# Attention maxima carried by transfers instead of a TensorE turn, a rotating bank for the sum, and value products spread evenly

**Profile.** How to read it: one execution, slowest core, us unless ns; L and a number is a source line. 1 busy time by engine, 2 the same in 40 slices (tenths; PEclk the granted TensorE clock), 3 DMA queues, 4 the chain that set the end, 5 groups by cost and what they waited for, 6 DMA issues and landing times. The chain is left out here.

```text
span 3008.0 us, 66231 instructions
## 1 busy us (share of the span) xinstructions
PE 2902.7 (97%) x27008; PEld 1266.9 (42%) x27008; DVE 2647.6 (88%) x2644; ACT 2399.2 (80%) x4488; POOL 481.8 (16%) x494
## 2 busy tenths in 40 slices
PE   8877999999999999999999999999999999999997
PEld 5533333333334333433344343333334333335665
DVE  1167899999999999999999999999999999984776
ACT  2215899998999999999999999999999888895443
POOL 2101111111111111111111111111111111003443
PEclk9988999999999999999999999999999999999999
DMA  6473433333332333223333333333333233223441
GB/s 200 158 251 124 111 98 99 99 99 98 98 97 93 96 97 96 90 94 95 96 94 95 96 96 99 99 99 99 99 97 97 92 97 97 85 65 125 135 124 57
DMA packets 203572, 318.48 MB, mean 106 GB/s; under 512 B 24400, under 2 KB 135632, under 8 KB 194800
## 3 DMA queue, kind: packets, MB, share of 16 engines
q1 hardware_dynamic: 203280, 314.40, 33.5%
HBM read 203.69 MB, written 110.10 MB: 104 GB/s over the span
## 5 line engine op out<-in xcount | busy, mean ns | idle before, releaser
L639 DVE TENSOR_REDUCE b_chunk_max<-pair 128x1 f32<-128x1024 f32 x2048 | 2416.0, 1220 | 84.2 <-PE pair L493 74.3
L604 ACT ACTIVATE b_probs<-pair 128x512 f32<-128x512 f32 x4096 | 2191.3, 596 | 269.1 <-PE pair L520 265.7
L520 PE MATMUL pair<-b_q,b_k 54*128 54x512 f32 x4096 | 1347.9, 553 | 34.2 <-issue 18.6
L532 PE MATMUL pair<-b_probs,b_v 128*32 128x256 f32 x16384 | 1297.1, 391 | 0.0
L493 PE MATMUL pair<-b_k,b_q 54*128 54x512 bf16 x4096 | 799.3, 387 | 2.0 <-DVE b_chunk_max L639 1.1
L520 PEld LDWEIGHTS pair<-b_q,b_k 54*128 54x128 f32 x4096 | 627.8, 190 | 136.9 <-ACT b_probs L604 71.6
L532 PEld LDWEIGHTS pair<-b_probs,b_v 128*32 128x32 f32 x16384 | 329.2, 108 | 556.0 <-issue 523.3
L493 PEld LDWEIGHTS pair<-b_k,b_q 54*128 54x128 bf16 x4096 | 196.6, 93 | 824.0 <-issue 783.9
L687 POOL TENSOR_TENSOR b_neg_parts<-b_neg_max,b_zeros 128x16 fp32r<-128x16 f32 x64 | 14.3, 223 | 2202.6 <-DVE b_neg_max L633 2202.6
L245 DVE TENSOR_TENSOR a_v<-pair,a_bv_rows 128x256 f32<-128x256 f32 x64 | 23.9, 419 | 138.6 <-PE pair L203 81.6
L1059 ACT ACTIVATE b_probs<-pair,c_b_col 128x512 f32<-128x512 f32 x128 | 77.5, 687 | 61.4 <-PE pair L1020 60.2
(11 more groups left out here) (54 smaller groups left out, 918.2 us busy)
## 6 DMA issues: line engine op xcount, KB each, us to landing
fine_parts<-b_fine SPq DMA_DIRECT2D x64, 512.0 KB, 14.1
b_k<-fine_parts SPq DMA_DIRECT2D x128, 256.0 KB
rows<-a_full SPq DMA_DIRECT2D x16, 1024.0 KB
v_rows<-a_v SPq DMA_DIRECT2D x4, 4096.0 KB, 15.3
b_row<-rows SPq DMA_DIRECT2D x64, 256.0 KB, 14.1
coarse_parts<-b_coarse SPq DMA_DIRECT2D x64, 256.0 KB, 10.7
b_q<-coarse_parts SPq DMA_DIRECT2D x128, 128.0 KB
b_k<-coarse_parts SPq DMA_DIRECT2D x128, 128.0 KB
```

The costliest lines, as they stand in the source:

```text
L520: nc.tensor.matmul(scores2[slot % XB], exact(k2[par][a:a + R2, t * P:(t + 1) * P]), exact(q2[par][a:a + R2, j // 2 * N:(j // 2 + 1) * N]), ...
L532: last = nc.tensor.matmul(out_ps[32 * j:32 * j + VW, half * VH:(half + 1) * VH], v2[head % 2][:, t * VW:(t + 1) * VW], probs[:, t % PR, j ...
L604: nc.scalar.activation(probs[:, t % PR, j * N:(j + 1) * N], scores2[slot_of(head, b) % XB], ACT.Exp).then_inc(slot_read, 1)
L639: nc.vector.tensor_reduce(chunk_max[head % 2][:, c:c + 1], scores1[c % 2][:, :], AX.X, ALU.max).then_inc(chunk_read, 1)
```

**Timings so far.**

| what | us |
|---|---|
| median of 3 runs (3008.57 to 3009.19) | 3009.18 |
| the profiled execution, its own time | 3009.84 |
| its span | 3008.0 |
| TensorE matmul (PE) busy | 2902.7 (97%) |
| VectorE (DVE) busy | 2647.6 (88%) |
| ScalarE (ACT) busy | 2399.2 (80%) |
| GpSimd (POOL) busy | 481.8 (16%) |
| granted TensorE clock, mean | 0.989 |
| DMA queue of the kernel, share of 16 engines | 33.5% |

**Computes.**

```python
Q = (x @ Wq + bq).reshape(B, S, H, Hd)
K = (x @ Wk + bk).reshape(B, S, H, Hd)
V = (x @ Wv + bv).reshape(B, S, H, Hd)
scores = jnp.einsum('bqhd,bkhd->bhqk', Q, K) * scale
scores = scores + _alibi_bias(S, H, x.dtype)[None]
attn = jax.nn.softmax(scores, axis=-1)
out = jnp.einsum('bhqk,bkhd->bqhd', attn, V).reshape(B, S, D)
x = _layernorm(x + (out @ Wo + bo))
P = jnp.einsum('bsd,dr->bsr', x, U1)
H = jax.nn.gelu(jnp.einsum('bsr,rf->bsf', P, V1) + b1)
Q = jnp.einsum('bsf,fr->bsr', H, U2)
x = _layernorm(x + jnp.einsum('bsr,rd->bsd', Q, V2) + b2)
```

**Patch.**

- The maxima's parts are stored to DRAM as they lie (128 queries by 32) and read back by four transfers whose source has single elements 32 apart, in the place of the TensorE turn and ScalarE's copy. The identity for the turn goes away.
- Four banks go round for the blocks and the sum; the sum takes the bank that has been free longest at each head's fifth half step, and the bank of the head before joins the ring when it has been copied out.
- The last value products of a head are done one half in each half step; ScalarE copies the sum one half step later.
- Pass 1 runs 8 steps ahead of pass 2 instead of 4; its first 48 chunks are done among the projections of the third and fourth batches (before: 40, all in the fourth), and the first transfers are put in another order.
- ScalarE waits for a free tile of probabilities once in two steps.

```diff
-SKEW = 4
+SKEW = 8
+PAIRS_IN_VALUES = {2: (0, 2, 4, 6), 3: (0, 2, 4, 6)}
-TURN_AT = 13 * NB + 2
 FIRST = 2 * SKEW
...
-    scores2 = [pairs[2 + i // 2][:, i % 2 * N:(i % 2 + 1) * N] for i in range(XB)]
-    out_ps = pairs[3][:, N:2 * N]
+    banks = [pairs[2 + i // 2][:, i % 2 * N:(i % 2 + 1) * N] for i in range(XB + 1)]
...
+    def share_banks():
+
+        bank_of, freed_by, out_bank, out_freed_by = {}, {}, {0: XB}, {}
+        free = [(i, None) for i in range(XB)]
+        for head in range(BH):
+            for half_step in range(2 * NT):
+                if head > 0 and half_step == 2 * LAG - 1:
+                    free.append((out_bank[head - 1], ("copy", head - 1)))
+                if head > 0 and half_step == 2 * LAG:
+                    out_bank[head], out_freed_by[head] = free.pop(0)
+                for b in (2 * half_step, 2 * half_step + 1):
+                    bank_of[head, b], freed_by[head, b] = free.pop(0)
+                    free.append((bank_of[head, b], ("block", head * BLOCKS + b)))
+        return bank_of, freed_by, out_bank, out_freed_by
...
+    def early_pair(b, tile, group):
+
+        places = [(2, i, None) for i in range(1, QK, 2)] + [(2, None, i) for i in PAIRS_IN_VALUES[2]]
+        places += [(3, i, None) for i in range(1, QK, 2)] + [(3, None, i) for i in PAIRS_IN_VALUES[3]]
+        if (b, tile, group) not in places:
+            return []
+        n = 2 * places.index((b, tile, group))
+        return [divmod(n, CH), divmod(n + 1, CH)]
...
                 def load_max(head):
 
-                    sp.wait_ge(slot_read, read(turn_slot(head)))
+                    sp.wait_ge(max_split, head + 1)
+                    sp.dma_start(maxima[head], neg_parts[head % 2][:, :]).then_inc(max_stored, 16)
+                    sp.wait_ge(max_stored, 16 * (head + 1))
                     for j in range(NB):
                         a = j % 2 * 64
                         sp.dma_start(q2[head % 2][a + RM:a + R2, j // 2 * N:(j // 2 + 1) * N].rearrange("i (t q) -> i t q", q=P),
-                                     neg_rows[head % 2][j * 2 * RT:(j + 1) * 2 * RT, :]).then_inc(max_in[head % 2], 16)
+                                     maxima[head, :, j * 2 * RT:(j + 1) * 2 * RT].rearrange("q (i t) -> i t q", i=2),
+                                     allow_slow_non_contiguous=True).then_inc(max_in[head % 2], 16)
...
-                first_phase["store_values"](sp, 0)
-                first_phase["load_next_x"](sp, 2)
-                first_phase["store_rows"](sp, 1)
                 load_rows(0)
                 load_rows(1)
                 sp.wait_ge(ones_set, 8)
                 store_parts(0)
+                first_phase["store_values"](sp, 0)
+                load_pass1(0)
+                first_phase["load_next_x"](sp, 2)
                 load_rows(2)
-                load_pass1(0)
+                store_parts(1)
+                load_pass1(1)
+                first_phase["store_rows"](sp, 1)
                 sp.wait_ge(ramps_in, 32)
                 load_pass2(0)
-                store_parts(1)
+                store_parts(2)
                 load_rows(3)
-                load_pass1(1)
-                store_parts(2)
                 first_phase["store_values"](sp, 1)
                 first_phase["load_next_x"](sp, 3)
-                for b in range(2, B):
-                    first_phase["store_rows"](sp, b)
-                    first_phase["store_values"](sp, b)
+                load_pass2(1)
+                first_phase["store_rows"](sp, 2)
+                first_phase["store_values"](sp, 2)
                 load_max(0)
-                during(0)
+                load_pass1(2)
+                first_phase["store_rows"](sp, 3)
+                first_phase["store_values"](sp, 3)
+                load_rows(4)
+                store_parts(3)
+                load_max(1)
...
                     for half in range(2):
                         if t >= LAG:
                             values(head, t - LAG, half)
-                        elif head > 0 and t < LAG - 1:
+                        elif head > 0:
                             values(head - 1, NT + t - LAG, half)
-                        elif head > 0 and half == 0:
-
-                            values(head - 1, NT - 1, 0)
-                            values(head - 1, NT - 1, 1)
-                        if t * NB + 2 * half == TURN_AT and head < BH - 1:
-                            turn_max(head + 1)
...
                 for head in range(BH):
                     for t in range(NT):
-
-                        act.wait_ge(half_added, (head * NT + t + 1) * 2)
                         for half in range(2):
-                            if t == LAG - 1 and half == 0 and head > 0:
+                            if t == LAG - 1 and half == 1 and head > 0:
                                 copy_out(head - 1)
-                            if t * NB + 2 * half == TURN_AT and head < BH - 1:
-                                copy_max(head + 1)
                             exp_block(head, t, 2 * half)
+                            if half == 1 and t % 2 == 1:
+                                probs_free(head * NT + t + 2)
                             exp_block(head, t, 2 * half + 1)
```

More of the change, by code:

```diff
@@ L266, with attention @@
 VH = N // 2
-TURN_AT = 13 * NB + 2
 FIRST = 2 * SKEW
-def attention(nc, ctx, pairs, rows, coarse, fine, ramps, alibi, v_rows, out_raw, identity_in):
+def attention(nc, ctx, pairs, rows, coarse, fine, ramps, alibi, v_rows, maxima, out_raw):
     def sb(name, shape, dt=F32):
@@ L292, in attention @@
     neg_parts = two(sb, "neg_parts", [P, 2 * NT])
-    neg_rows = two(sb, "neg_rows", [2 * NT, P])
-    ident = sb("ident", [P, P])
     out_sb = two(sb, "out_", [P, N])
     scores1 = pairs[0:2]
-    scores2 = [pairs[2 + i // 2][:, i % 2 * N:(i % 2 + 1) * N] for i in range(XB)]
-    out_ps = pairs[3][:, N:2 * N]
+    banks = [pairs[2 + i // 2][:, i % 2 * N:(i % 2 + 1) * N] for i in range(XB + 1)]
     ones_set = sem("ones_set")
@@ L314, in attention @@
     max_split = sem("max_split")
-    max_turned = sem("max_turned")
-    ident_in = sem("ident_in")
+    max_stored = sem("max_stored")
     block_made = sem("block_made")
-    slot_read = sem("slot_read")
+    block_read = sem("block_read")
     half_added = sem("half_added")
@@ L329, in landed @@
         return (head // 2 + 1) * 16 * loads
[L331 to L347, removed]
+    def share_banks():
[11 more added lines that the diff above has]
+        return bank_of, freed_by, out_bank, out_freed_by
+    bank_of, freed_by, out_bank, out_freed_by = share_banks()
     def halves_added(head, t, half):
         return 2 * PR + (head * NT + t) * 2 + half + 1
+    def early_pair(b, tile, group):
[5 more added lines that the diff above has]
+        return [divmod(n, CH), divmod(n + 1, CH)]
     def run(first_phase, next_phase):
@@ L439, in _ @@
                 first_phase["load_inputs"](sp)
-                sp.dma_start(ident[:, :], identity_in).then_inc(ident_in, 16)
                 for n in range(2):
@@ L486, in pass1_chunk @@
                         pe.wait_ge(pass1_in[par], landed(head, LOADS1))
-                    if head == 1 and c == FIRST:
-                        pe.wait_ge(slot_read, read(turn_slot(0)))
                     pe.wait_ge(chunk_read, head * CH + (c + 1))
@@ L495, in pass1_chunk, with wait_bank @@
                     last.then_inc(chunk_made, 1)
[L497 to L510, removed]
+                def wait_bank(user):
+                    if user is not None:
+                        kind, n = user
+                        pe.wait_ge(block_read if kind == "block" else out_copied, n + 1)
                 def block_of(head, t, j):
                     b, a, par = t * NB + j, j % 2 * 64, head % 2
-                    slot = slot_of(head, b)
                     if b == 0:
@@ L518, in block_of @@
                         pe.wait_ge(max_in[par], landed(head, LOADSM))
-                    wait_slot(slot)
-                    nc.tensor.matmul(scores2[slot % XB], exact(k2[par][a:a + R2, t * P:(t + 1) * P]),
+                    wait_bank(freed_by[head, b])
+                    nc.tensor.matmul(banks[bank_of[head, b]], exact(k2[par][a:a + R2, t * P:(t + 1) * P]),
                                      exact(q2[par][a:a + R2, j // 2 * N:(j // 2 + 1) * N]),
@@ L526, in values @@
                     if half == 0:
-                        pe.wait_ge(slot_read, read(slot_of(head, t * NB + NB - 1)))
+                        pe.wait_ge(block_read, head * BLOCKS + t * NB + NB)
                         if t == 0 and head > 0:
-                            pe.wait_ge(out_copied, head)
+                            wait_bank(out_freed_by[head])
                     for j in range(NB):
-                        last = nc.tensor.matmul(out_ps[32 * j:32 * j + VW, half * VH:(half + 1) * VH], v2[head % 2][:, t * VW:(t + 1) * VW],
```

(40 more changed lines are left out.)

**Forecast.** VectorE's chunk maxima were taken to set the pace through the 64 heads. From 3009 us, 37 us for waits in 62 heads and 10 us at the start were subtracted, giving about 2962 us, range 2935 to 3030.

**After the run.** Run time went up by 19.1%.

The changed kernel took 3582.07 us (median of 4 runs, 3579.16 to 3588.68) against 3008.88 us (3006.84 to 3009.19): a ratio of 1.191, with a 95% interval of 1.1889 to 1.193. It is 573 us slower. The profiled execution has a span of 3582.9 us.

What follows compares the result with a forecast made beforehand.

Steps and rivals of the forecast that it cites:

- the time of the four single-element loads: Maxima read back from DRAM each head: four transfers of 1024 single elements, some 11 us, or 19 us one behind another.
- The room left for them: With 8 steps of skew, 7.4 steps of 2.4 us less 4 us for negating, splitting and storing leave some 14 us.
- The rival: Two-partition transfers on fewer DMA engines land 8 us late every head: 3480 us, far more if only two; slower 0.28.
- the pace: Through the 64 heads VectorE sets it: 38.6 us a head, 37.9 of them reductions, 0.7 to 0.9 idle.
- The head's start: Removing the turn's wait and spreading the last value products' half step saves 0.6 us in each of 62 heads, 37 us.
- the beginning: TensorE's standstill from 240 to about 253 us, before attention, mostly closes: 10 us, no more because later transfers crowd the queue.

**Why the prediction was wrong.**

It forecast 2962 us, range 2935 to 3030, at 0.66 for faster; the kernel took 3582 us. The main cause is the transfers of the maxima, and it is shown: the changed kernel with only the maxima turned by TensorE again took 2913.6 us, so the transfers cost 668 us and the rest of the change gained 95.

**The step that failed: the time of the four single-element loads.** The prediction took 11 us for them (2.7 + 4 x 2), or 19 us one behind another, scaled from one load of 1024 single elements that landed in 4.7 us. That load had 128 partitions as its destination; these have two. The trace's packets show that its elements took only some 1.2 us of its 4.7, with up to 20 under way at a time, so the 4.7 us held almost no price of an element. In the changed kernel the head starts 18.4 us after the first of the four is issued, with the DMA share at 0.12 and 1 GB/s at first. That the 19 us lies near it is luck: it is four times a landing and no time of elements. Three runs bear on why the loads are slow. With every load issued twice, the second set into unread partitions, the kernel took 4676 us, 17.1 us more a head: the time grows with what is loaded and is no fixed latency. With the same 4096 single elements read from DRAM by one transfer into 32 partitions, and whole rows copied on from there, they landed in 4.0 us at a DMA share of 0.53 to 0.60, and the kernel took 2918.5 us. The packets say the same: one of 4 bytes takes 9 ns in both, but in the changed kernel at most 5 are under way at a time, and with the load into 32 partitions up to 29. So neither the number of elements by itself nor the way over DRAM is the cost of the reads, but how few engines share the elements. The third run does not fit so simply: with the single elements in the store, from 128 partitions to DRAM, that store took 16.8 us to land and the kernel 3357 us, and why writes are slow is open. The Trainium skill, "DMA: Bandwidth & Descriptors", section "Why a DMA increments its semaphore by 16 and not by 1", says that a transfer uses the largest number of engines up to 16 that divides the slowest dimension of both of its sides. That makes two for these loads and 16 for the one of 32 partitions; the shares of 0.12 and of over 0.5 agree, though the trace does not name the engine of a packet.

**The room left for them was also sized too large.** The prediction left some 14 us after negating, splitting and storing. The store alone took 5.2 us to land, and from there to the head's first block there were 1445.65 - 1434.87 = 10.8 us. 18.4 us of loads into 10.8 us leaves a stand of some 7.6 us in one head read closely, and it is 8.35 us on average over 41 heads. The prediction's own 19 us against its own 14 was already 5 us late in every head, and against the real room it is 8 us late; the sum left this out.

**The rival was right in mechanism, and in size by luck.** The prediction's way to the other side was that transfers into two partitions are spread over fewer engines and land 8 us late in every head, 3480 us. The wait measured is 8.35 us a head. But no row stood behind the 8 us, and the rival expected far more if only two engines carried the loads, which is what the share of 0.12 points to. Slower had a chance of 0.28 and should have had more than half, since the kernel before issued no load of single elements into two partitions to speak for the other view. What the sum by 8 us a head lacks is TensorE's clock: in the head read closely TensorE works for some 4 us after the stand before it is back at full speed, with 0.50 (1.2 GHz, the lower of its two levels) granted in one window of 5 us and 0.83 in the next. A head took 47.6 us, against 37.5 us with the turn: 10.1 us for a wait of 8.35.

**VectorE did not set the pace at 37.9 us; the step was slowed by something else.** The prediction held VectorE for full at 37.9 us of reductions a head and allowed a gain of 0.6 us. With the turn put back, the rest of the change took 37.5 us a head in place of 38.6, a gain of 1.1 us, and VectorE's 1705 reductions were busy 1973.8 us, 1.158 us each in place of 1.180. So the busy time of reductions close together is no fixed price: each lasts 1.220 us, but the next can begin before the last ends. By their starts in the trace they follow each other in 1.13 us at the closest, in 1.215 us in the median before, and in 1.142 us with the turn put back. VectorE, busy all the time by the profile, still had room. What held the pace for the most part was ScalarE's wait for a free tile of probabilities, which the prediction did not weigh. Moved alone in the kernel before, from ahead of every step's first exponential to ahead of the last one of every second step, it gave 2948.9 us, 59 of the 95 us, and the step fell from 2.36 to 2.30 us. The products that the old wait asks for had been issued two steps earlier, so by the order of the program there was nothing left to wait for, and the moved wait asks for later ones. That the wait's own handling at that place costs the time is argued from this and not shown, nor is it shown whether its place or its number counts.

**The head's start was overpriced, the beginning was underpriced.** Against that one edit, the whole rest of the change takes 37.5 us a head in place of 37.7, about 0.2 us, with the turn still done. And with the loads of the maxima spread over more engines and no turn at all, the kernel takes the same time as with the turn (2918.5, with runs from 2899 to 2932, against 2913.6 us): to take the turn away for transfers gains nothing that these runs can show. What the turn costs by itself stays open, because these transfers still leave TensorE standing for 24.7 us in 2000 us, half a microsecond a head. At the beginning the change closes TensorE's gap and ends the projections sooner: with the turn put back, the first block starts at 226.92 us, before at 252.99 us, a gain of 26 us where the prediction took 10. In the changed kernel itself the 26 us are lost again in a stand of 28.8 us for the second head's maxima, whose store was issued 16 us after they were ready, behind another load on the same queue. The terms add up: 64 x 1.1 + 26 = 96 us, against 95 measured.

**What to carry to other kernels.**

Before a transfer is priced from another one, compare the outermost sizes of both sides: 4096 single elements took 4.0 us to land in 32 partitions, and 18.4 us when they went to two partitions at a time. If a layout must be changed through DRAM, read the elements into a tile with many partitions first and copy whole rows on from there. Try single-element writes before building on them: as a store they took 16.8 us even from 128 partitions. And look at every short idle stretch that comes back in each step, even on an engine that seems to have slack: moving one semaphore wait of ScalarE, at an idle stretch of 0.22 us, shortened each step by 0.06 us and the kernel by 59 us, while taking the TensorE turn away for quick transfers gained nothing measurable.

**What the runs showed of the hardware that was not expected.**

- Single-element reads into two partitions had at most 5 elements under way at a time, those into 32 partitions up to 29, at 9 ns for a packet in both. If two engines carry the former, each takes about 8.3 ns an element (17.1 us a head for 2048 more on each). The engine that issues them was held too: 11.64 us for four such loads, 2.6 us for four loads of whole rows.
- A store of 4096 single elements from 128 partitions to DRAM took 16.8 us to land, a read of as many from DRAM into 32 partitions 4.0 us. The reason is open.
- A semaphore wait of ScalarE, for products issued two steps earlier, went with 0.22 us of idle time before each step's first exponential; moving it left 0.10 us there, and gave 0.06 us a step and 59 us of 3009 in the whole.
- Reductions of 1.220 us each started 1.13 us apart at the closest, and were busy for 1.180 us a reduction before and 1.158 with the turn put back: busy time divided by count was no floor for what the engine could reach.
